# A third buffer for x2, a second for the power, other orders on four queues, and scores one product earlier

**Profile.** The page is one execution under the profiler, slowest core; times in us unless marked ns, Lnnn a source line. Parts: engine busy times, 40 slices in busy tenths (PEclk is TensorE's granted clock), DMA queues, the critical chain, the costliest instruction groups (busy, mean ns, idle before and its releaser), DMA issues.

```text
span 258.5 us, 4029 instructions
## 1 busy us (share of the span) xinstructions
PE 234.2 (91%) x1262; PEld 123.0 (48%) x1262; DVE 184.1 (71%) x364; ACT 173.8 (67%) x295; POOL 61.0 (24%) x168
## 2 busy tenths in 40 slices
PE   6999899999999596998999879989798799998993
PEld 2898336465544153444444444434343344434462
DVE  1775899968875697849793987489766973684543
ACT  2303769942784966897679767996699659464643
POOL 1001365113443033302331231304230330033000
PEclk9999999999999979999999999999999999999998
DMA  6999979890593299647956489539542953444342
GB/s 206 377 425 374 396 174 159 240 253 8 101 355 72 41 240 208 165 81 107 268 198 122 81 251 237 98 71 258 102 81 42 245 130 74 123 121 83 118 170 81
DMA packets 69936, 44.82 MB, mean 173 GB/s; under 512 B 63671, under 2 KB 63927, under 8 KB 67486
## 3 DMA queue, kind: packets, MB, share of 16 engines
q1 hardware_dynamic: 68965, 43.37, 63.4%
q0 software_dynamic: 288, 1.05, 2.4%
q10 hardware_dynamic: 664, 0.18, 0.3%
HBM read 20.42 MB, written 8.39 MB: 111 GB/s over the span
## 4 chain that ended last, share of the span: by engine, by line
DVE 25%; PE 19%; ACT 18%; issue 11%; DMA 10%; POOL 9%; SPq 7%; POOLq 0%; DVEq 0%; ACTq 0%
DVE wv L1216 5%; DMA angle_w<-in_phi 5%; DVE stats L1077 5%; ACT wk L901 4%; ACT h L852 4%; SPq L278 3%; DVE x L1163 3%; DVE stats L1169 3%; ACT L901 3%; ACT h_split L856 3%; PE re L563 3%; DMA hT<-h_split 3%; PE re L565 3%; PE re L564 3%; DMA angle_w<-in_phi_noise 2%
## 5 line engine op out<-in xcount | busy, mean ns | idle before, releaser
L563 PE MATMUL re<-w_hi,hT 128*128 128x512 f16 x100 | 38.0, 380 | 7.2 <-DMA hT<-h_split 7.1
L852 ACT ACTIVATE h<-x,shift,rstd 128x512 f32<-128x512 f32 x28 | 22.7, 812 | 28.3 <-POOL shift L436 28.3
L563 PE MATMUL im<-w_hi,hT 128*128 128x512 f16 x100 | 37.9, 379 | 0.0
L565 PE MATMUL re<-w_hi,hT 128*128 128x512 f16 x100 | 37.9, 379 | 0.0
L565 PE MATMUL im<-w_hi,hT 128*128 128x512 f16 x100 | 37.9, 379 | 0.0
L564 PE MATMUL re<-w_lo,hT 128*128 128x512 f16 x100 | 37.9, 379 | 0.0
L564 PE MATMUL im<-w_lo,hT 128*128 128x512 f16 x100 | 37.9, 379 | 0.0
L429 POOL TENSOR_TENSOR veps<-mv,eps 128x1 f32<-128x1 f32 x28 | 10.0, 357 | 115.6 <-DVE mv L1176 115.6
L1194 DVE SCALAR_TENSOR_TENSOR h_split<-h,h_split 128x512 f16<-128x512 f32 x32 | 21.9, 684 | 15.2 <-ACT h_split L856 14.5
L1216 DVE TENSOR_TENSOR wv<-x,wk 128x2048 f32<-128x2048 f32 x7 | 16.0, 2292 | 17.2 <-ACT wk L901 17.2
L1169 DVE BATCH_NORM_STATS2 stats<-x 128x6 f32<-128x512 f32 x32 | 22.1, 691 | 0.8
(11 more groups left out here) (214 smaller groups left out, 519.9 us busy)
## 6 DMA issues: line engine op xcount, KB each, us to landing
out_rows<-wv SPq DMA_DIRECT2D x7, 1024.0 KB, 4.6
xb<-in_x SPq DMA_DIRECT2D x5, 1024.0 KB, 7.5
xTb<-in_xT SPq DMA_DIRECT2D x3, 1024.0 KB, 9.6
wqT<-in_x SPq DMA_DIRECT2D x2, 1024.0 KB, 5.1
wk<-in_Wk SPq DMA_DIRECT2D x2, 512.0 KB, 5.4
wqT<-in_WqT SPq DMA_DIRECT2D x4, 256.0 KB, 7.5
wv<-in_Wv SPq DMA_DIRECT2D x1, 1024.0 KB, 13.5
wo<-in_Wo SPq DMA_DIRECT2D x1, 1024.0 KB, 16.4
```

The source lines that it names most:

```text
L563: nc.tensor.matmul(bank_[:, :], hT[j][:, 0, k, :], w_hi[part][:, k, :], start=(k == 0), stop=False)
L565: last = nc.tensor.matmul(bank_[:, :], hT[j][:, 1, k, :], w_hi[part][:, k, :], start=False, stop=(k == CH - 1))
L852: nc.scalar.activation(h[j % 2][:, :], x2[b][:, j, :], ACT.Identity, bias=shift2[:, j:j + 1], scale=rstd2[:, j:j + 1]).then_inc(h_made, 1)
```

**Starting point.**

- time, median of 3 runs: 260.45 us (259.8 to 262.03)
- the profiled execution's own time: 260.3 us
- its span: 258.5 us
- granted TensorE clock, mean: 0.991 of full
- TensorE matmuls busy: 234.2 us (91%)
- VectorE busy: 184.1 us (71%)
- ScalarE busy: 173.8 us (67%)
- GpSimd busy: 61.0 us (24%)
- first queue of DMA, share of 16 engines: 63.4%
- chain that ended last, by engine: DVE 25%, PE 19%, ACT 18%, issue 11%, DMA 10%, POOL 9%, SPq 7%

**Computes.**

```python
def reference(x, ctx, mask, ...):        # x (2, 2048, 512), ctx (2, 77, 512), f32
    q = layernorm(x) @ Wq + bq
    k = ctx @ Wk + bk;  v = ctx @ Wv + bv
    s = where(mask, q @ k.T / sqrt(512), -1e9)
    x = x + softmax(s) @ v @ Wo + bo
    h = layernorm(x)
    real = h @ cos(theta + theta_noise)  # 512 x 512
    imag = h @ sin(phi + phi_noise)
    return x + sqrt(real * real + imag * imag)
```

**Patch.** x2 has three places instead of two (the third is `angle_w[1]`) and the power two (the second is `angle_w[0]`), and `residual` and `add_squares` wait for the `finish` of one group earlier than before. On ScalarE the four `high_of_x` and the squares of tile 1 stand ahead of `roots`, and each `high_half` comes one square earlier. On VectorE `finish` stands behind the second residual instead of ahead of the first, `low_half` of tile 2 moves into the next step, and `add_squares` of tiles 0 and 2 move. SyncE sends the transpose of the next group's first tile ahead of the store. On TensorE the scores are put into the third tile's imaginary and the fourth tile's real product, instead of the two products of the fourth tile.

```diff
--- before.py
+++ after.py
@@ -173,6 +173,10 @@
         result = wv
 
 
+        third_x2 = angle_w[1][:, :].rearrange("p (t d) -> p t d", t=TILES)
+        second_power = angle_w[0][:, :].rearrange("p (t d) -> p t d", t=TILES)
+        x2_of = [(x2[0][:, :, :], x2[1][:, :, :], third_x2)[m % 3] for m in range(GROUPS)]
+        power_of = [(power[:, :, :], second_power)[n % 2] for n in range(GROUPS)]
         x_of = [xb[0], xb[1], xb[0], wqT, xb[1], xb[0], wqT, xb[1]]
         y = [wo[:, i, :] for i in range(2)]
         y_halves = angle_n[0][:, :].bitcast(F16)
@@ -341,10 +345,12 @@
                 if n + 2 < GROUPS:
                     for j in range(TILES):
                         transpose_y(n + 2, j)
+                if n < LAST:
+                    transpose_h(n + 1, [0])
                 sp.wait_ge(result_made, n)
                 sp.dma_start(out[(n - 1) % BATCH, (n - 1) // BATCH], result[:, :, :]).then_inc(stored, 16)
                 if n < LAST:
-                    transpose_h(n + 1, [0, 1])
+                    transpose_h(n + 1, [1])
 
 
 
@@ -674,17 +680,17 @@
                 attend(n + 1, batch, 0)
                 feed(n, 2, 0)
                 attend(n + 1, batch, 1)
-                feed(n, 2, 1)
+                if more:
+                    feed_and_score(n, 2, 1, n + 2, 1 - batch, 0)
+                else:
+                    feed(n, 2, 1)
                 attend(n + 1, batch, 2)
                 if more:
-                    feed_and_score(n, 3, 0, n + 2, 1 - batch, 0)
+                    feed_and_score(n, 3, 0, n + 2, 1 - batch, 2 * CH)
                 else:
                     feed(n, 3, 0)
                 attend(n + 1, batch, 3)
-                if more:
-                    feed_and_score(n, 3, 1, n + 2, 1 - batch, 2 * CH)
-                else:
-                    feed(n, 3, 1)
+                feed(n, 3, 1)
 
 
             pe.wait_ge(a_ready, CH)
@@ -849,7 +855,7 @@
 
                 act.wait_ge(lo_made, TILES * m + j - 1)
                 act.wait_ge(shift2_made, TILES * m + j - TILES + 1)
-                nc.scalar.activation(h[j % 2][:, :], x2[b][:, j, :], ACT.Identity,
+                nc.scalar.activation(h[j % 2][:, :], x2_of[m][:, j, :], ACT.Identity,
                                      bias=shift2[:, j:j + 1], scale=rstd2[:, j:j + 1]).then_inc(h_made, 1)
                 act.wait_ge(h_made, TILES * m + j + 1)
                 act.wait_ge(hT_ready[j], 16 * m)
@@ -898,7 +904,7 @@
 
             def roots(n):
                 act.wait_ge(power_made, TILES * (n + 1))
-                nc.scalar.activation(power[:, :, :], power[:, :, :], ACT.Sqrt).then_inc(root_made, 1)
+                nc.scalar.activation(power_of[n], power_of[n], ACT.Sqrt).then_inc(root_made, 1)
 
             def values_turned(c):
 
@@ -970,21 +976,17 @@
                 square(n, 0, 0)
                 square(n, 0, 1)
                 if more:
-                    high_of_x(n + 2, 0)
+                    for j in range(TILES):
+                        high_of_x(n + 2, j)
+                square(n, 1, 0)
+                square(n, 1, 1)
                 roots(n - 1)
-                if more:
-                    high_of_x(n + 2, 1)
-                square(n, 1, 0)
-                if more:
-                    high_of_x(n + 2, 2)
-                    high_of_x(n + 2, 3)
-                square(n, 1, 1)
+                high_half(n + 1, 1 - b, 0)
                 square(n, 2, 0)
-                high_half(n + 1, 1 - b, 0)
+                high_half(n + 1, 1 - b, 1)
                 square(n, 2, 1)
-                high_half(n + 1, 1 - b, 1)
+                high_half(n + 1, 1 - b, 2)
                 square(n, 3, 0)
-                high_half(n + 1, 1 - b, 2)
 
             for n in range(1, LAST):
                 step(n, n % BATCH)
@@ -995,13 +997,13 @@
                 square(LAST, j, 0)
                 square(LAST, j, 1)
                 act.wait_ge(power_made, TILES * LAST + j + 1)
-                nc.scalar.activation(power[:, j, :], power[:, j, :], ACT.Sqrt).then_inc(root_made, 1)
+                nc.scalar.activation(power_of[LAST][:, j, :], power_of[LAST][:, j, :], ACT.Sqrt).then_inc(root_made, 1)
             for half in range(2):
                 square_half(half, 0)
                 square_half(half, 1)
                 act.wait_ge(power_made, TILES * GROUPS + half)
                 cols_ = slice(HALF_DIM * half, HALF_DIM * half + HALF_DIM)
-                nc.scalar.activation(power[:, TILES - 1, cols_], power[:, TILES - 1, cols_], ACT.Sqrt).then_inc(root_made, 1)
+                nc.scalar.activation(power_of[LAST][:, TILES - 1, cols_], power_of[LAST][:, TILES - 1, cols_], ACT.Sqrt).then_inc(root_made, 1)
 
         @block.vector
         def _(dve):
@@ -1158,15 +1160,15 @@
 
                 dve.wait_ge(att_mm, TILES * m + j + 1)
                 dve.wait_ge(inv_total_made, m + 1)
-                if not isinstance(m, int) or m > 1:
-                    dve.wait_ge(result_made, m - 1)
-                nc.vector.scalar_tensor_tensor(out=x2[b][:, j, :], in0=att_bank[j % 2][:, :], scalar=inv_total[:, j:j + 1],
+                if m > 2:
+                    dve.wait_ge(result_made, m - 2)
+                nc.vector.scalar_tensor_tensor(out=x2_of[m][:, j, :], in0=att_bank[j % 2][:, :], scalar=inv_total[:, j:j + 1],
                                                in1=x_of[m][:, j, :], op0=ALU.mult, op1=ALU.add).then_inc(x2_made, 1)
 
             def stats_of_x2(m, b, j):
 
                 dve.wait_ge(x2_made, TILES * m + j + 1)
-                nc.vector.bn_stats(stats2[:, j, :], x2[b][:, j, :]).then_inc(stats2_made, 1)
+                nc.vector.bn_stats(stats2[:, j, :], x2_of[m][:, j, :]).then_inc(stats2_made, 1)
 
             def stats_ready(m, j):
 
@@ -1203,9 +1205,9 @@
             def add_squares(n, j):
                 dve.wait_ge(re_squared, TILES * n + j + 1)
                 dve.wait_ge(im_squared, TILES * n + j + 1)
-                if not isinstance(n, int) or n > 0:
-                    dve.wait_ge(result_made, n)
-                nc.vector.tensor_tensor(power[:, j, :], sq_re[j % 2][:, :], sq_im[j % 2][:, :],
+                if n > 1:
+                    dve.wait_ge(result_made, n - 1)
+                nc.vector.tensor_tensor(power_of[n][:, j, :], sq_re[j % 2][:, :], sq_im[j % 2][:, :],
                                         ALU.add).then_inc(power_made, 1)
 
             def finish(n, b):
@@ -1213,7 +1215,7 @@
                 dve.wait_ge(root_made, n + 1)
                 if not isinstance(n, int) or n > 0:
                     dve.wait_ge(stored, 16 * n)
-                nc.vector.tensor_tensor(result[:, :, :], x2[b][:, :, :], power[:, :, :], ALU.add).then_inc(result_made, 1)
+                nc.vector.tensor_tensor(result[:, :, :], x2_of[n], power_of[n], ALU.add).then_inc(result_made, 1)
 
             dve.wait_ge(v_consts, 4)
             for c in range(CH):
@@ -1314,6 +1316,7 @@
                 more = n + 2 < GROUPS
                 if n > 1:
                     softmax_shift(m, a)
+                    low_half(n, 2)
                     if more:
                         stats_of_later_x(n + 2)
                     low_probs(m)
@@ -1331,17 +1334,15 @@
                     dve.wait_ge(a_total_made, 1)
                     nc.vector.reciprocal(a_unscale[:, :], a_total[:, :]).then_inc(a_unscale_made, 1)
                     dve.wait_ge(a_unscale_made, 1)
+                add_squares(n, 0)
                 if more:
                     low_of_x(n + 2, 0)
-                finish(n - 1, a)
-                if more:
                     low_of_x(n + 2, 1)
                 residual(m, a, 0)
+                stats_of_x2(m, a, 0)
+                stats_ready(m, 0)
                 if more:
                     low_of_x(n + 2, 2)
-                stats_of_x2(m, a, 0)
-                stats_ready(m, 0)
-                add_squares(n, 0)
                 mean_of_x2(m, 0)
                 if more:
                     low_of_x(n + 2, 3)
@@ -1350,21 +1351,22 @@
                 stats_ready(m, 1)
                 add_squares(n, 1)
                 mean_of_x2(m, 1)
+                finish(n - 1, a)
                 low_half(m, 0)
                 residual(m, a, 2)
                 stats_of_x2(m, a, 2)
                 stats_ready(m, 2)
-                add_squares(n, 2)
+                low_half(m, 1)
                 mean_of_x2(m, 2)
-                low_half(m, 1)
                 residual(m, a, 3)
                 stats_of_x2(m, a, 3)
                 stats_ready(m, 3)
-                low_half(m, 2)
+                add_squares(n, 2)
                 mean_of_x2(m, 3)
 
             for n in range(1, LAST):
                 step(n, n % BATCH)
+            low_half(LAST, 2)
             add_squares(LAST - 1, 3)
             low_half(LAST, 3)
             finish(LAST - 1, 0)
@@ -1372,16 +1374,16 @@
                 add_squares(LAST, j)
                 dve.wait_ge(root_made, LAST + j + 1)
```

(6 more changed lines are left out.)

**After the run.** New time over old: 0.948, so faster.

The changed kernel takes 247.21 us (246.64 to 247.81) against 260.52 us of the kernel before beside it: a ratio of 0.948, 95% interval 0.943 to 0.953, 13.3 us faster. The time lies inside the range, 4.8 us under the likeliest case.

What follows compares the result with a forecast made beforehand. VectorE's in-order chain of waits, not the nearly full TensorE, was taken to set the time. Half of TensorE's idle, about 1.4 us in each of six steady steps, gives 260.45 - 8.4 = 252 us, range 246 to 258.

Steps and rivals of the forecast that it cites:

- the likeliest case: Whole kernel: the predicted time of 252 us, with a chance of 0.78 for faster by over 1%.
- The root and the addition of the result stand ahead of the first residuals, and moving them feeds TensorE: VectorE, steady step: root wait and addition, about 4.8 us, go from ahead of the first two residuals to behind them.
- the forecast of 8.4 us: Six steady steps: whole predicted saving, about 1.4 us of TensorE's idle recovered in each.
- Only half of TensorE's idle comes back, since VectorE will wait again for the root and ScalarE for GpSimd's shifts: Steady step: waits before the next first tile's low half leave about 1.4 of TensorE's 2.96 us idle recovered.
- Six steady steps, and a root behind four further squares: Saving of about 1.4 us counted in six steady steps; ScalarE's root placed behind four further squares.
- The scores end one product earlier, so the logits come earlier: TensorE, scores: they end one product earlier, so the next logits need not follow the last product; no size given.
- The earlier scores could stall TensorE on the transposed y, by 0.7 us in each step: TensorE, steady steps: y stall plus delayed first low half, about 0.7 us longer each, 264.5 us; slower by over 1%: 0.09.
- More room for x2 and power makes the moves legal: Buffers: more room for x2 and power lets root and addition go behind the first two residuals; no size given.

**Why the prediction came out on the right side and too small.**

The main cause of the 13.3 us is that TensorE, which VectorE had starved of operands, no longer waits: it was busy for 24.44 us of a 27.40 us step before and for all of a 24.68 us step after, and its three largest waits of the steps fell from 15.4 us to 4.3 us in the run. Three parts of the change do it together. On the kernel before, moving ScalarE's root and VectorE's addition of the result (with the third x2 and the second power) gave 3.9 us; with the low half of the third tile moved behind the next logits as well, 8.9 us; the whole change gave 13.3 us, and of that 4.2 us go when SyncE's order alone is put back, the store of the result ahead of the next transpose.

- *The root and the addition of the result stand ahead of the first residuals, and moving them feeds TensorE.* Right in mechanism. With these two moves alone undone, in the changed kernel with the scores in their old place, the time went from 247.13 to 255.29 us: 8.2 us. That this is close to the forecast of 8.4 us is luck: that sum was meant for the whole change, as half of TensorE's idle time in six steps. And the two moves need companions. Only the addition moved, ScalarE's root left where it was, made the kernel slower, 270.68 us: VectorE then stood 3.90 us for the next y behind the same root. Both moved, with nothing else but the buffers, brought 3.9 us; TensorE still waited 5.0 us for the transposed h in three steady steps, and 1.6 us once the low half of the third tile was moved too. The rest is the 1 MB store, which then goes out just ahead of the transpose of the next h: with the store first again, the changed kernel took 251.41 us, 4.2 us more, and TensorE waited 4.1 us for the transposed h.
- *Only half of TensorE's idle comes back, since VectorE will wait again for the root and ScalarE for GpSimd's shifts.* This step failed. Both waits came, 1.21 us and 2.8 us in a steady step, but neither reached TensorE, which after the first step stood for no transposed h. Its idle came back nearly whole, 2.72 us of a step (27.40 - 24.68) for 2.96 us of idle. The term that was missing is a second stand of VectorE in the same chain: 1.29 us in each step for ScalarE's h of the third tile, ahead of the logits. The prediction's sum left it out, though it stands in the trace before. Moving this low half behind the next logits, and nothing else, gave 255.04 us, 5.8 us less than before, with the step at 26.13 us: 1.27 us shorter. This is more than the 4.8 us by which the prediction was too high. The gains do not simply add: 3.9 and 5.8 us alone are 8.9 us together. SyncE's order, worth 4.2 us, had no term either.
- *Six steady steps, and a root behind four further squares.* Two readings were off. The gain lies in the five stretches between the third and the eighth softmax maximum, 12.85 us of the 12.9 us of the span, and not in the last step; five steps of 1.4 us would have been 7 us. And the root stands behind two further squares and three further y.
- *The scores end one product earlier, so the logits come earlier.* Wrong, though the prediction put no number on it. With the scores back in the fourth tile the kernel took 247.13 us. VectorE comes to the logits in its own order: in the changed kernel the last score matmul began at 145.06 us and the logits at 148.97 us, which leaves 3.9 us of room.
- *The earlier scores could stall TensorE on the transposed y, by 0.7 us in each step.* Right as a danger, not in its form. Moved alone on the kernel before, they cost 2.9 us (263.03 against 260.17 us), with TensorE waiting 15.3 us for y. But the steps stayed at 27.39 us except one of 30.12 us, where the granted clock was 0.89; in the others the stall took the place of other waits. In the changed kernel the four y come ahead of the root, their transposes go out within 6.10 instead of 9.91 us, and 3.4 of the 4.3 us of stall that are left lie in the first step.
- *More room for x2 and power makes the moves legal.* Right by the program: with two x2 the residual of one group waits for the very addition that is to be put behind it. The buffers alone were not tried; the addition and the buffers without the root were 10.5 us slower than before.

**What to carry to other kernels.**

When an engine in program order feeds the fullest engine, list every idle time of it in one steady step, not the longest alone: here, beside 2.5 us for a root, 1.3 us for a half stood in the same chain, and moving the instruction that waited 1.29 us made the step 1.27 us shorter. Where an engine waits for another that makes its next operand behind the same work, moving the waiting instruction alone only hands the wait on (270.68 us); both have to be reordered. When an addition is put off, look at what its result triggers: a 1 MB store sent just ahead of a transpose that TensorE needed cost 4.2 us, by queue order alone. And read the granted clock of a step before a longer step is put down to a wait: the early scores' one long step ran at 0.89.

**What was not expected of the hardware.**

A small GpSimd operation stretches when it meets VectorE's long addition of two f32 tensors in SBUF. In the timeline of the changed kernel:

```profile
214.21 2.26 DVE L1218 TENSOR_TENSOR wv<-angle_w 128x2048 f32<-128x2048 f32 x1
214.37 2.15 POOL L435 TENSOR_TENSOR veps<-mv,eps 128x1 f32<-128x1 f32 x1 [2.47 <-DVE mv L1178]
...
220.49 0.19 POOL L435 TENSOR_TENSOR veps<-mv,eps 128x1 f32<-128x1 f32 x1 [2.54 <-DVE mv L1178]
```

The same operation of one element per partition takes 0.19 us beside other work and 2.15 us when it begins 0.16 us into the addition; both end within 0.05 us of each other. The second one ran inside a residual of VectorE, whose one large input lies in the other memory, PSUM; inside a 0.66 us low half of a y, with two large inputs in SBUF, it took 0.55 us (at 187.94 us). The Trainium skill says in "GPSIMD Engine Reference", section "Key points", that GpSimd shares its SBUF interfaces with VectorE and contends with VectorE's instructions that have two SBUF inputs; this trace agrees, with 2.15 against 0.19 us. So a long addition should not be put where GpSimd makes a shift that the next tile waits for; what the stretch costs this kernel was not measured.
